# First value projection between the first two score steps, a new order of work between the two layers, and six clip masks made by GpSimd

## The edit

The weights of the first layer's value projection arrive in a transfer of their own, ahead of the second half of x; the output weights and the value bias move from pack_b to pack_c. PE computes V0.0 after the scores of step 0 and before those of step 1, instead of after those of step 1, and ACT takes it out between the two exponentials of step 0. GpSimd makes the clip masks of steps 8 to 13 (three instructions of 1024 columns), which DVE made; DVE still makes those of steps 0 to 7, 14 and 15. DVE's first bias mask moves from step 12 to step 16. Between the layers V1.0 moves ahead of the first half scores, Q1.1 from right behind these to behind K1.2, T1.3 ahead of K1.1; on DVE and ACT the statistics of the last tile and the copies of K1.0 and Q1.0 come before those of blocks 1 and 2.

```diff
-    [("K0.first", 6, "act"), ("Q0.0", 7, "dve"), ("K0.rest", 4, "act"), ("V0.0", 6, "act"), ("K0.1", 7, "dve"),
+    [("K0.first", 6, "act"), ("Q0.0", 7, "dve"), ("K0.rest", 4, "act"), ("V0.0", 7, "act"), ("K0.1", 7, "dve"),
      ("V0.1", 6, "act"), ("Q0.1", 6, "dve"), ("BO", 6, "dve")]
     + [("O0.0", 6, "dve"), ("O0.1", 4, "dve"), ("O0.2", 0, "dve"), ("T1.0", 6, "act"), ("O0.3", 3, "dve"), ("K1.0", 1, "act"),
-       ("Q1.0", 2, "act"), ("Q1.1", 6, "act")]
-    + [("T1.1", 5, "act"), ("T1.2", 7, "act"), ("K1.1", 4, "act"), ("T1.3", 7, "act"), ("K1.2", 5, "act"),
-       ("V1.0", 0, "dve"), ("V1.1", 7, "dve")]
+       ("Q1.0", 2, "act"), ("V1.0", 5, "dve")]
+    + [("T1.1", 7, "act"), ("T1.2", 4, "act"), ("T1.3", 6, "act"), ("K1.1", 7, "act"), ("K1.2", 4, "act"), ("Q1.1", 0, "act"),
+       ("V1.1", 7, "dve")]
...
-        NORM_ORDER = [0, 1, 2, 4, 5, 3, 6, 7] + [2 * PARTS + g for g in range(len(GROUPS))]
+        NORM_ORDER = [0, 1, 2, 4, 6, 3, 5, 7] + [2 * PARTS + g for g in range(len(GROUPS))]
...
             sp.dma_start(a_in[:, :], pack_a).then_inc(a_loaded, DMA)
             sp.dma_start(adj_int[:, :, :], adj_t_view[:, 0:2, 0:HALF]).then_inc(first_adj_loaded, DMA)
+            sp.dma_start(w_v0[:, :], value_weights).then_inc(v_loaded, DMA)
             sp.dma_start(b_in[:, :], pack_b).then_inc(b_loaded, DMA)
...
                 bank_free("BO")
-                pe.matmul(bank_of("BO")[:, 0:P], b_in[:, B_V:B_V + P], w_t["O0"], start=True, stop=True).then_inc(filled, 1)
+                pe.wait_ge(c_loaded, DMA)
+                pe.matmul(bank_of("BO")[:, 0:P], c_in[:, C_V:C_V + P], w_t["O0"], start=True, stop=True).then_inc(filled, 1)
 
             def project1(name):
                 which, (t0, t1) = name[0], SPANS[name]
                 bank_free(name)
-                if name == "V1.0":
+                if name == "Q1.1":
                     pe.wait_ge(half_masked, 1)
...
                 pe.wait_ge(l0_exped, 2 * s + 2)
                 if s == 0:
                     pe.wait_ge(consts_made, 4)
-                    taken_from("V0.0")
...
             def other_half_scores():
                 taken_from("K1.2")
+                taken_from("V1.0")
                 pe.wait_ge(q1_moved[0], 2 * DMA)
                 for r in range(HEADS):
                     rows = slice(HD * r, HD * (r + 1))
...
                 if p == 2:
                     pe.wait_ge(half_masked, HEADS)
                     pe.wait_ge(q1_moved[1], 2 * DMA)
-                    taken_from("V1.0")
...
             fill("K0.rest")
             project_keys0("K0.rest", (1, 4))
             score0(0)
+            pe.wait_ge(v_loaded, DMA)
+            fill("V0.0")
+            project_values0(0)
             for s in range(STEPS):
                 if s + 1 < STEPS:
                     score0(s + 1)
                 if s == 0:
                     pe.wait_ge(b_loaded, DMA)
-                    fill("V0.0")
-                    project_values0(0)
                     fill("K0.1")
                     project_keys0("K0.1", (4, 8))
...
             project_last_out0(3)
-            pe.wait_ge(c_loaded, DMA)
             taken_from("T1.0")
             fill("K1.0")
             project1("K1.0")
             fill("Q1.0")
             project1("Q1.0")
+            pe.wait_ge(l0_scaled, STEPS - 1)
+            fill("V1.0")
+            project1("V1.0")
             half_scores()
-            fill("Q1.1")
-            project1("Q1.1")
-            pe.wait_ge(l0_scaled, STEPS - 1)
+            pe.wait_ge(l0_logged, STEPS)
             fill("T1.1")
             turn_x1(1)
-            pe.wait_ge(l0_logged, STEPS)
+            pe.wait_ge(l0_scaled, STEPS)
             fill("T1.2")
             turn_x1(2)
+            fill("T1.3")
+            turn_x1(3)
             taken_from("T1.2")
-            pe.wait_ge(l0_scaled, STEPS)
             fill("K1.1")
             project1("K1.1")
-            fill("T1.3")
-            turn_x1(3)
             taken_from("T1.3")
             fill("K1.2")
             project1("K1.2")
-            fill("V1.0")
-            project1("V1.0")
+            fill("Q1.1")
+            project1("Q1.1")
             other_half_scores()
...
                 if u % 2 == 0:
-                    dve.wait_ge(clip_made, s // 2 + 1)
+
+                    if 8 <= s < 14:
+                        dve.wait_ge(pool_clip_made, s // 2 - 3)
+                    else:
+                        dve.wait_ge(clip_made, s // 2 + 1 if s < 8 else 5)
...
                     if s % 2 == 0 and s < 6:
                         make_clip_masks(0, (s + 2) * HALF, 2 * HALF)
-                    elif s % 2 == 0 and s + 2 < STEPS:
+                    elif s == 12:
                         make_clip_masks(STEP[s + 2][0], (s + 2) * HALF, 2 * HALF)
                 if s == 1:
                     take_keys0("K0.1", (4, 8))
                     scale(s - 2)
                 if s == 11:
                     first_stats(0)
-                if s == 12:
-                    make_bias_masks(0, 2)
                 if s == 13:
                     second_stats(0)
                 if s == 15:
                     add_residual0(1)
                     first_stats(1)
+                if s == 16:
+                    make_bias_masks(0, 2)
             last_stats(2)
             off_mean(2)
             affine(2)
-            second_stats(2)
-            second_stats(1)
             last_stats(3)
             off_mean(3)
-            normalise0(2)
+            second_stats(1)
+            second_stats(2)
             affine(3)
             second_stats(3)
+            normalise0(2)
             normalise0(3)
+            take_values1("V1.0")
             for h in range(HEADS):
                 half_mask_max(h)
-            take_values1("V1.0")
             for h in range(HEADS):
                 other_half_mask_max(h)
...
             act.wait_ge(consts_made, 3)
             for s in range(STEPS):
                 exp0(2 * s)
+                if s == 0:
+                    take_values0(0)
                 if s in (12, 14):
                     deviation(s // 2 - 6)
-                if s:
+                if 0 < s < STEPS - 1:
                     log_sums(s - 1)
                 exp0(2 * s + 1)
-                if s == 0:
-                    take_values0(0)
+                if s == STEPS - 1:
+                    log_sums(s - 1)
                 if s:
                     inverse_sums(s - 1)
                 if s == 3:
...
             inverse_sums(STEPS - 1)
             deviation(4)
             take_turned_x1(0)
-            deviation(5)
-            deviation(3)
             deviation(6)
             take_keys1("K1.0")
             take_queries1("Q1.0")
+            deviation(3)
+            deviation(5)
             deviation(7)
-            take_queries1("Q1.1")
             take_turned_x1(1)
             take_turned_x1(2)
+            take_turned_x1(3)
             take_keys1("K1.1")
-            take_turned_x1(3)
             take_keys1("K1.2")
+            take_queries1("Q1.1")
...
+            def make_clip_masks(s):
+                cols = slice(s * HALF, (s + 2) * HALF)
+                pool.wait_ge(adj_t_loaded[STEP[s][0]], DMA)
+                pool.tensor_scalar(clip_mask[:, cols], clip_mask[:, cols], 0.0, 0.5, ALU.is_equal, ALU.subtract).then_inc(pool_clip_made, 1)
...
             add(3)
             bias_input(0, x_beta, BETA)
             add(4)
+            make_clip_masks(8)
             bias_input(1, x_beta, BETA)
             add(5)
             add(6)
+            make_clip_masks(10)
             add(7)
             pool.wait_ge(taken["dve"], taken_by("BO"))
             bias_input(0, x_bo, BO0)
             bias_input(1, x_bo, BO0)
+            make_clip_masks(12)
...
+    value_weights = dram_in("value_weights", (P, P))
-        [np.asarray(L1_gnn_wq).T, wk1, moved(wk1), np.asarray(L1_gnn_wv).T, np.asarray(L1_gnn_wo).T]
+        [np.asarray(L1_gnn_wq).T, wk1, moved(wk1), np.asarray(L1_gnn_wv).T, np.asarray(L1_gnn_wo).T, np.asarray(L0_gnn_Wo).T, values]
...
-        pack_b = np.concatenate([x_b.T[:, HALF:], np.asarray(L0_gnn_Wv).T, np.asarray(L0_gnn_Wo).T, values], axis=1)
+        pack_b = np.ascontiguousarray(x_b.T[:, HALF:])
```

More of the change, by code:

```diff
@@ L48 @@
 A_COLS = A_B + 5
-B_X, B_W, B_V = 0, HALF, HALF + 2 * P
-B_COLS = B_V + P
 C_W = 0
-C_ROWS = 5 * P
+C_V = 6 * P
+C_ROWS = 7 * P
 BO0, BO1, BV1, GAMMA, BETA = range(5)
@@ L144, in build @@
     pack_a = dram_in("pack_a", (P, A_COLS))
-    pack_b = dram_in("pack_b", (P, B_COLS))
+    pack_b = dram_in("pack_b", (P, HALF))
+    value_weights = dram_in("value_weights", (P, P))
     pack_c = dram_in("pack_c", (P, C_COLS))
@@ L164, in build @@
         a_in = sb("a_in", [P, A_COLS])
-        b_in = sb("b_in", [P, B_COLS])
+        b_in = sb("b_in", [P, HALF])
+        w_v0 = sb("w_v0", [P, P])
         c_in = sb("c_in", [P, C_COLS])
@@ L201, in build @@
         rstd = sb("rstd", [P, norms, 4])
```

(18 more changed lines are left out.)

## The computation

```python
# layer 0: x is (8, 1024, 128), 4 heads of 32, keys in 8 chunks of 128
scores = jnp.einsum('bhnd,bhjcd->bhnjc', q, kc) / jnp.sqrt(Dh)
scores = jnp.clip(scores, -10.0, 10.0)
scores = jnp.where(mask == 0, -10.0, scores)       # mask: adj, per chunk of 128 keys
attn = softmax(scores, axis=-1)                    # within each chunk
ctx = jnp.einsum('bhnjc,bhjcd->bhnd', attn, vc)
out = (ctx @ Wo.T + bo) + x
out = (out - mu) * rsqrt(var + EPS) * gamma + beta
x = layernorm(x + out)
# layer 1
scores = jnp.einsum('bhnd,bhmd->bhnm', q, k) / jnp.sqrt(HD)
scores = jnp.where(adj == 0, -inf, scores)
attn = softmax(scores, axis=-1)
out = attn @ v  @ wo.T + bo
x = layernorm(x + out)
```

## Baseline

| | before |
|---|---|
| median of 3 runs | 158.64 us (158.47 to 158.69) |
| the profiled execution's own time | 160.25 us |
| its span, slowest core (core 6) | 158.4 us |
| spans of the 8 cores | 154.5 to 158.4 us |
| granted TensorE clock, core 6 / cores 3, 4, 5 | 0.976 / 1.000 |
| PE, DVE, ACT, POOL busy (core 6) | 141.5, 129.2, 116.5, 69.6 us |
| chain of waits, by engine | PE 64%, DVE 12%, ACT 9%, POOL 4%, DMA 4%, issue 4% |
| PE / DVE / POOL busy from 52 to 66 us (14 us) | 11.19 / 13.93 / 11.04 us |
| PE / DVE / POOL busy from 80 to 85 us (5 us) | 3.70 / 1.52 / 4.92 us |
| PE busy from 93 to 125 us (32 us) | 32.00 us |

### Profiler output for the unedited kernel

One profiled execution on the slowest core, in us unless ns is written; L12 is line 12 of the kernel. 1 busy time (PEld: TensorE's weight loads), 2 busy tenths in 40 slices (PEclk: granted clock), 3 DMA queues, 4 the chain that ended last, 5 costly groups with the idle time before them and its releaser, 6 DMA issues.

```text
span 158.4 us, 4196 instructions; the slowest of 8 cores (154.5 to 158.4 us)
## 1 busy us (share of the span) xinstructions
PE 141.5 (89%) x1664; PEld 82.4 (52%) x1664; DVE 129.2 (82%) x246; ACT 116.5 (74%) x206; POOL 69.6 (44%) x62
## 2 busy tenths in 40 slices
PE   7849989999999877896866999999999999999990
PEld 2315223223345545564333867567876777777970
DVE  0287698999999999958537999789989798979952
ACT  3235899979896877966253988898869986998741
POOL 7700004566372997496899999400003100211120
PEclk9986999999999999999599999999999999999999
DMA  5999992299930000000020000030000100001011
GB/s 136 238 145 141 225 199 29 25 143 134 177 58 4 0 4 0 4 2 0 21 50 0 2 0 4 0 70 0 2 4 0 37 0 0 4 3 36 0 37 33
DMA packets 8323, 7.80 MB, mean 49 GB/s; under 512 B 2416, under 2 KB 6512, under 8 KB 8304
## 3 DMA queue, kind: packets, MB, share of 16 engines
q0 software_dynamic: 4976, 3.93, 19.4%
q1 hardware_dynamic: 3328, 3.61, 8.6%
HBM read 10.42 MB, written 0.52 MB: 69 GB/s over the span
## 4 chain that ended last, share of the span: by engine, by line
PE 64%; DVE 12%; ACT 9%; POOL 4%; DMA 4%; issue 4%; SPq 0%; DVEq 0%; POOLq 0%; ACTq 0%
PE psum L532 17%; PE psum L552 9%; PE psum L514 9%; PE psum L437 7%; PE psum L453 6%; PE psum L472 5%; DVE stage L738 5%; DMA adj_int<-adj_t 4%; ACT stage L1027 3%; PE psum L353 2%; PE psum L374 2%; POOL context_sum L1143 2%; DVE scaled L747 2%; ACT ring L989 2%; PE psum L581 1%
## 5 line engine op out<-in xcount | busy, mean ns | idle before, releaser
L738 DVE SCALAR_TENSOR_TENSOR stage<-psum,clip_mask 128x1024 f32<-128x1024 f32 x32 | 37.8, 1215 | 3.1 <-issue 1.6
L989 ACT ACTIVATE ring<-stage 128x1024 f32<-128x1024 f32 x32 | 33.7, 1052 | 7.9 <-DVE stage L738 7.9
L1027 ACT ACTIVATE stage<-stage,row_max 128x1024 f32<-128x1024 f32 x32 | 36.5, 1147 | 2.5 <-DVE row_max L819 2.4
L829 DVE CUSTOM_DVE_ANT_0 stage<-psum,bias_mask 128x1024 f32<-128x1024 f32 x28 | 33.2, 1220 | 5.2 <-issue 4.2
L532 PEld LDWEIGHTS psum<-ident,stage 128*128 128x128 f32 x256 | 27.4, 140 | 14.0 <-ACT stage L1027 7.6
L532 PE MATMUL psum<-ident,stage 128*128 128x128 f32 x256 | 32.8, 278 | 1.6 <-ACT stage L1027 1.2
L1143 POOL TENSOR_TENSOR context_sum<-context_sum,scaled 128x512 f32<-128x512 f32 x11 | 14.1, 1284 | 31.9 <-DVE scaled L747 31.9
L1037 ACT ACTIVATE ring<-psum 128x512 f32<-128x512 f32 x32 | 17.3, 594 | 8.9 <-PE psum L532 8.9
L1177 POOL TENSOR_SCALAR bias_mask<-bias_mask 128x2048 bf16<-128x2048 bf16 x3 | 21.3, 7088 | 0.9 <-issue 0.7
L437 PE MATMUL psum<-q,k 32*128 32x128 f32 (+2 forms) x256 | 18.7, 405 | 3.3 <-DVE stage L738 2.9
L841 DVE COPY ring<-psum 128x512 f32<-128x512 f32 x32 | 20.7, 683 | 0.0
(11 more groups left out here) (111 smaller groups left out, 167.8 us busy)
## 6 DMA issues: line engine op xcount, KB each, us to landing
bias_mask<-adj POOLq DMA_DIRECT2D x1, 2048.0 KB, 18.1
clip_mask<-adj_t POOLq DMA_DIRECT2D x5, 256.0 KB, 12.7
c_in<-pack_c SPq DMA_DIRECT2D x1, 640.0 KB, 9.2
adj_int<-adj_t SPq DMA_DIRECT2D x1, 512.0 KB, 7.1
clip_mask<-adj_t POOLq DMA_DIRECT2D x1, 512.0 KB, 15.3
x_tok<-x SPq DMA_DIRECT2D x1, 512.0 KB, 12.3
b_in<-pack_b SPq DMA_DIRECT2D x1, 448.0 KB, 7.7
a_in<-pack_a SPq DMA_DIRECT2D x1, 386.5 KB, 3.2
```

What stands on the lines that cost most here:

```text
L738: dve.scalar_tensor_tensor(out=stage[:, u % STAGE, :].rearrange("p (h n) -> p h n", h=2), in0=pair_banks(u), scalar=0.5, in1=mask_of(s)[:, ...
L829: dve.tensor_tensor_reduce(out=stage[:, u % STAGE, :], in0=psum[:, 2 * (u % 2):2 * (u % 2) + 2, :].rearrange("p b n -> p (b n)"), in1=bias ...
L989: act.activation(ring[:, u % (2 * RING), :], stage[:, u % STAGE, :], ACT.Exp, scale=EXP_SCALE0).then_inc(l0_exped, 1)
L1027: act.activation(stage[:, u % STAGE, :], stage[:, u % STAGE, :], ACT.Exp, bias=row_max[:, u:u + 1], scale=-1.0, accum_out=row_sum[:, u:u + ...
```

## Expected

PE and DVE take turns as the limit in layer 0, projections and copies bound the passage, and PE bounds layer 1. The sum was 158.6 - 1.5 + 1.4 - 3.5 = 155.0 us, range 153.0 to 157.2.

## Measured

The kernel now needs 0.61% more time.

The changed kernel took 159.63 us (median of 4 runs, 159.49 to 159.67), the kernel before 158.66 us (4 runs, 158.47 to 158.75). The ratio is 1.0061, 95% interval 1.0044 to 1.0078: slower, by 1.0 us.

The account below looks back on a forecast made before the run.

Parts of the forecast that it names:

- The start: Layer 0, steps 1 and 2: V0.0 moved into the wait for the first masks leaves the path, 1.5 us gained.
- The masks: Layer 0: late GpSimd clip masks stall DVE twice, about 1.5 us each; less the masks DVE sheds, 1.4 us lost.
- Between the layers: Passage to layer 1: V1.0 early and Q1.1 behind the keys nearly end DVE's two waits, 3.5 us gained.
- Q1.1 still arrives before the next scores need it: Between the layers: Q1.1, moved behind the keys, is still in time for the next scores; no cost counted.
- The clock, left to the range as a gain: Slowest core: denser work on PE may shorten its two stretches at the lower clock; no size given.
- The way to the other side, 159.5 us: Late masks push GpSimd's adds, affine step and first block's normalisation back 5 us; DVE and the passage wait: 159.5 us.

## Afterwards

### Why the prediction was wrong

The prediction was 155.0 us, 3.6 us faster; the kernel took 159.63 us, 1.0 us slower. The main cause is that GpSimd makes the clip masks of steps 8 to 13 too late, so that VectorE waits for them. With the masks alone put back on VectorE the changed kernel took 155.53 us instead of 159.63, and with the same three instructions on GpSimd, only ahead of its first adds, 155.77 us. The masks alone, added to the kernel before, made it 164.18 us. The second cause is the late Q1.1 (the queries of layer 1 behind the first tile): computed early again, it alone brought 157.69 us. With both put back the kernel took 154.31 us.

**The start, predicted -1.5 us by taking the value projection V0.0 out of a wait of VectorE: mis-sized.** I took V0.0 at 2.07 us and VectorE's wait of 1.38 us from core 6, whose granted clock was 0.79 there, in an execution that took 160.25 us where the median was 158.66. At the full clock V0.0 took 1.16 us, VectorE had no wait ahead of the clips of step 2 (core 4), and from the first clips to those of step 2 it was 6.28 us instead of 6.54. With this part of the change alone the ratio to the kernel before was 0.9979 (0.9937 to 1.002).

**The masks, predicted +1.4 us: the mechanism was right, the term was mis-sized.** The waits came as forecast: 1.41 and 1.39 us on the clips of steps 8 and 10, where two of about 1.5 us were said, and 3.64 us for a mask, where 3.55 was estimated (the estimate had the first mask 1.6 us late; its own figures, 34.52 + 1.29 + 3.55 against 37.68, give 1.7). The step that failed is what was taken off: "less the masks and the bias mask that DVE sheds there". The shed masks gave next to nothing: ahead of step 7 VectorE, rid of an instruction of 0.41 us, waited 0.65 us for PE's scores instead of 0.31, and only between steps 10 and 12 did 0.4 us come back. Moving the bias mask away did give what it takes: with the clip masks on VectorE and the bias mask at step 16, it was 42.84 us from the clips of step 2 to those of step 14, against 58.60 - 14.88 = 43.72 us before. But it is no part of the offload and hid its price. By themselves the late masks cost 45.85 - 42.84 = 3.0 us there: two waits of 1.4 us, 0.6 us because VectorE's own mask of step 14 was blocked (1.26 instead of 0.66 us), less those 0.4 us. With the bias mask layer 0 lost 45.85 - 43.72 = 2.1 us, not 1.4.

**Between the layers, predicted -3.5 us by ending VectorE's waits for the value projection V1.0 and for the other half scores: too high.** The two waits went as forecast, but the 3.07 us of the first were read on core 6, whose clock was 0.72 from 74 to 80 us; at the full clock it was 2.42 us, and with 0.41 us before and 0.34 us after for the other, 2.5 us went. From the clips of step 14 to the masks on the other half scores it was 22.39 us before and 19.78 after: -2.6 us. The half masks start 0.6 us later than the lag of layer 0 explains, as the copy of V1.0 now stands in front of them.

**"Q1.1 still arrives before the next scores need it": wrong, a cost put at nothing.** I looked at when the matmul would be done, and not at the copy, the two DMA issues and the landing behind it, nor at PE's order, in which the transposes of the first units stand behind those scores. ScalarE took Q1.1 at 79.90, and PE, after a wait of 2.42 us, started on it at 83.35. At the full clock this gave back 1.3 us (5.32 against 3.98 us from the other half masks to the next row maximum), on cores with a lowered clock up to 3.0 us (6.97 us). With Q1.1 early again it was 4.0 us on all eight cores, and the kernel took 1.9 us less, though at the full clock only 0.5 us remained at the end, as layer 1 lost 0.7 us elsewhere.

At the full clock the terms add up: -0.26 + 2.13 - 2.61 + 1.34 - 0.15 (layer 1) = +0.45 us. So the four terms missed by 1.2, 0.7, 0.9 and 1.3 us, all to the same side, and no one of them carries the miss alone. On the slowest cores of the two profiled executions, core 6 before and core 5 after, the same points give -2.10 (start) + 3.01 (layer 0) - 4.15 (passage) + 2.66 (Q1.1) - 0.02 = -0.60 us. The start and the passage gave more there than predicted, but the masks and Q1.1 cost 5.7 us instead of 1.4. That execution of the kernel before was 1.6 us above the median of its kernel, and this turns the -0.6 us into the +1.0 us of the metric.

**The clock, left to the range as a gain: it went the other way.** I expected denser work on PE to shorten the stretches at the lower clock. Two of them went (0.79 from 9 to 17 us and 0.72 from 74 to 80 us on core 6), but others came behind the new waits: 0.66 from 82 to 92 us on core 2, behind the 2.41 us in which PE waited for Q1.1, and 0.89 from 50 to 66 us on core 5, behind 1.71 us in which it waited for a scaled step that the late masks had pushed back (1.11 us before). Other cores had the same waits and kept a clock of 1.00. The slowest core of the changed kernel stood 1.6 us or more above the full-clock cores in each of its runs; with the masks on VectorE it was about 1 us, and seven of the eight cores still fell to 0.79 from 77 to 85 us, around the wait for Q1.1. Only with the masks on VectorE and Q1.1 early did every core of the profiled execution keep a mean clock of 0.997 or more. So the hoped-for gain on the slowest core did not come while masks and Q1.1 were late. The rows agree with the Trainium skill, page "TensorE: Matmul & The Clock Gate", Part 1, by which the array's clock is at half rate by default and only activity of the array releases it.

**The way to the other side, 159.5 us,** by which the late masks push GpSimd's later work back and VectorE and the passage wait for that, was close in time by luck. GpSimd's affine step and the normalisation of the first block did come later, but VectorE and the passage did not wait for them. The price came from the waits for the masks, from Q1.1 and from the clock.

### What to carry to other kernels

Work moved to a slower engine must be placed by the time at which its consumer needs it: three masks of 3.64 us each on GpSimd cost 3.9 us more behind its adds than ahead of its first ones, where they cost no more than on VectorE (155.77 against 155.53 us). Relieving an engine that takes turns with another as the limit gains nothing when it then waits for the other; look at the wait ahead of the next instruction before taking the saving into the sum. And a projection is due when its last user needs it, which includes the copy, the transfer and everything that stands behind that user in the engine's order. Take durations for a sum from a core at the full clock, and look separately at what the slowest core adds.

### What was not expected of the hardware

A short stall of PE can cost more than its length, by the clock behind it, and not on every core. The wait of 2.4 us for Q1.1 stood on all eight cores of the changed kernel; from the masks on the other half scores to the next row maximum they took 5.3 us where the clock stayed at 1.00 and up to 7.0 us elsewhere, against 4.0 us on every core with Q1.1 early.

The same late masks, added alone to the kernel before, cost 2.9 us on a core at a clock of 1.000 and 6.8 us on the slowest (146.5 against 139.7 us from the clips of step 2 to the end). The slowest met a lower clock twice, 0.72 from 56 to 62 us and 0.50 from 80 to 86 us. The first cost it next to nothing up to the clips of step 14; 3.6 us were lost in the second, long after the last mask. What brought this second one was not shown.

VectorE's mask of 128x1024 in bf16 took 0.42 us alone and 1.26 us at step 12 of the changed kernel. There GpSimd's multiplication by gamma ran from 55.10 to 56.36, and the mask, started at 55.39, ended at 56.65, 0.29 us behind it. With the masks back on VectorE that multiplication ran from 51.49 to 52.77 and the mask from 52.39 to 53.05, again 0.28 us behind it. By the Trainium skill, page "SBUF — State Buffer", section "SBUF: two separate sides", VectorE in a two-port mode and GpSimd take one shared port pair as an exclusive lock, so that the one who comes second is blocked for the whole instruction of the first. These rows agree: the mask ends 0.28 or 0.29 us behind GpSimd's multiplication, whenever it began. But beside a one-input mask of GpSimd, in the run that makes these masks ahead of the first adds, the rows differ from the rule, and they decide. There a mask of VectorE that began 0.43 us into a GpSimd mask of 3.64 us (17.64 against 17.21, core 2) took 0.89 us and ended 2.32 us ahead of its end; one that began 1.22 us into the next (24.54 against 23.32) took 0.42 us, as undisturbed. One that began 3.02 us into it (22.97 against 19.95, core 3) took 0.90 us and ended 0.28 us behind it. In these rows such a GpSimd mask holds VectorE up only near its start and its end.
